# Layer 1 of a graph network: single chunks in the first places, pairs by rank behind them, and the closing steps of a block inside the loop

**Profile.** One profiled execution on the slowest core, in us unless ns is written; L12 is line 12 of the kernel. 1 busy time (PEld: TensorE's weight loads), 2 busy tenths in 40 slices (PEclk: granted clock), 3 DMA queues, 4 the chain that ended last, 5 costly groups with the idle time before them and its releaser, 6 DMA issues.

```text
span 2839.5 us, 26510 instructions
## 1 busy us (share of the span) xinstructions
PE 1957.0 (69%) x8140; PEld 1453.6 (51%) x8140; DVE 1512.9 (53%) x3166; ACT 650.2 (23%) x1234; POOL 2045.5 (72%) x2157
## 2 busy tenths in 40 slices
PE   7895566788878888879878555565565565565554
PEld 6884445565555565556555344444444444444443
DVE  6774767787778777777775332223223223222225
ACT  4633323434343434443422000000000000000004
POOL 5845777777777777777772677777777777777773
PEclk9996677888888988898899778668768767867866
DMA  7456555656565665666552533333333333333332
GB/s 226 185 188 230 145 146 149 181 163 183 170 176 166 181 181 167 172 174 181 166 158 78 160 104 105 105 104 104 105 104 104 104 105 104 104 105 104 104 104 86
DMA packets 168505, 403.13 MB, mean 142 GB/s; under 512 B 49741, under 2 KB 75820, under 8 KB 160682
## 3 DMA queue, kind: packets, MB, share of 16 engines
q0 software_dynamic: 95312, 261.58, 33.7%
q1 hardware_dynamic: 73050, 139.85, 14.1%
HBM read 325.41 MB, written 75.86 MB: 141 GB/s over the span
## 4 chain that ended last, share of the span: by engine, by line
POOL 51%; issue 18%; PE 16%; DVE 10%; ACT 2%; DMA 2%; DVEq 0%; POOLq 0%; ACTq 0%; SPq 0%
POOL Z L881 50%; PE PB L1932 6%; PE PB L1884 4%; PE PB L2043 3%; DVE Z L1400 3%; DVE ACC L1372 2%; DMA Z<-tab,KI 2%; PE PB L2007 1%; PE PB L2048 0%; DVE ERM L1381 0%; POOL Z L834 0%; ACT L1652 0%; DVEq L1348 0%; ACT OHZ L1703 0%; PE PB L2046 0%
## 5 line engine op out<-in xcount | busy, mean ns | idle before, releaser
L881 POOL DMA_INDIRECT Z<-tab,KI x1963 | 1871.6, 953 | 664.9 <-issue 590.9
L1932 PE MATMUL PB<-Z,OHZ 128*128 128x260 f32 (+1 forms) x3926 | 1202.3, 470 | 525.9 <-DMA Z<-tab,KI 394.8
L1932 PEld LDWEIGHTS PB<-Z,OHZ 128*128 128x128 f32 x3926 | 913.3, 240 | 761.4 <-DMA Z<-tab,KI 414.8
L1372 DVE TENSOR_TENSOR ACC<-ACC,PB 128x260 f32 (+1 forms) x997 | 421.3, 423 | 910.7 <-PE PB L1932 893.3
L1833 ACT ACTIVATE ACC<-ACC 128x256 f32<-128x256 f32 x20 | 6.2, 400 | 1222.9 <-DVE ACC L1372 1222.9
L1400 DVE TENSOR_TENSOR Z<-Z,PB 128x2048 f32<-128x2048 f32 (+1 forms) x125 | 283.9, 2271 | 0.0
L2043 PE MATMUL PB<-w,ht 128*128 128x512 f32 x480 | 266.4, 718 | 1.8 <-ACT ht L1762 1.8
L2007 PE MATMUL PB<-pick,ERM 128*128 128x16 f32 (+1 forms) x504 | 112.1, 372 | 170.7 <-DVE ERM L1381 170.7
L2007 PEld LDWEIGHTS PB<-pick,ERM 128*128 128x128 f32 (+1 forms) x504 | 108.7, 327 | 183.7 <-DVE ERM L1381 183.7
L2043 PEld LDWEIGHTS PB<-w,ht 128*128 128x128 f32 x480 | 110.5, 237 | 135.6 <-issue 133.0
L1722 ACT ACTIVATE OHZ<-OHZ,kid 128x4096 bf16<-128x4096 bf16 (+1 forms) x32 | 115.7, 3616 | 214.9 <-DMA OHZ<-dlt 214.9
(11 more groups left out here) (353 smaller groups left out, 1545.7 us busy)
## 6 DMA issues: line engine op xcount, KB each, us to landing
OHZ<-dlt SPq DMA_DIRECT2D x31, 1024.0 KB
Z<-tab,KI POOLq DMA_INDIRECT x1963, 2.8
tab<-st SPq DMA_DIRECT2D x120, 256.0 KB, 3.0
tab<-Z SPq DMA_DIRECT2D x24, 1040.0 KB, 4.2
TD<-typ SPq DMA_DIRECT2D x31, 256.0 KB
tab<-Z SPq DMA_DIRECT2D x5, 1024.0 KB, 8.4
xn<-xb SPq DMA_DIRECT2D x30, 128.0 KB, 2.2
X<-xn SPq DMA_DIRECT2D x6, 640.0 KB, 9.4
```

What stands on the lines that cost most here:

```text
L881: pool.indirect_dma_start(to, None, tab, at).then_inc(d_fe[g % 2][part(g, k) * layer], 16)
L1372: dv.tensor_tensor(a, a, bank(done + i)[:, 0:width], ALU.add).wait_op(*previous, "sem-ge").then_inc(*o.of(s_add))
L1932: last = pe.matmul(p, OH[:, slot, k + i, :], rows_, start=(i == 0), stop=(i == n - 1))
```

**Starting point.**

- median of 3 runs: 2839.13 us (2837.69 to 2842.33)
- the profiled execution: 2841.21 us, its span 2839.5 us
- busy in the span: POOL 2045.5, PE 1957.0, DVE 1512.9, ACT 650.2 us
- `L881`, the indirect DMAs of both layers: 1963, mean 953 ns
- mean granted TensorE clock: 0.804

**Reference program.**

```python
def _L1_gnn_ref(node_feats, src, dst, edge_types, basis, comp, loop_w, h_bias, ln_gamma, ln_beta):
    W = jnp.einsum('rb,bio->rio', comp, basis)
    h_all = jnp.einsum('ni,rio->nro', node_feats, W)
    msgs = h_all[src, edge_types]
    agg = jax.ops.segment_sum(msgs, dst, num_segments=node_feats.shape[0])
    rgcn_out = agg + node_feats @ loop_w + h_bias
    h = jax.nn.gelu(rgcn_out + node_feats, approximate=False)
    mu = jnp.mean(h, axis=-1, keepdims=True)
    var = jnp.mean(jnp.square(h - mu), axis=-1, keepdims=True)
    return (h - mu) * jax.lax.rsqrt(var + LN_EPS) * ln_gamma + ln_beta
...
x = x + _L1_gnn_ref(h, ..., src, dst, edge_type_8, ...)
```

**Change tried.** The single chunks take places 1 to 31, in the first group; place 0 stays empty and is not fetched. The pairs take places 32 to 967, in order of rank. A table `ENDS` says for each few ranks which group must have been added (`ready`), at which group VectorE takes mean and variance (`at`), and at which it scales and adds to x (`then`). Gelu and the root are ScalarE's as before; the shares of TensorE, ScalarE and GpSimd in the scaling and the addition go away, and VectorE does them in two operations a block. A store waits for its block alone. The table of boundaries (`end61`, `base61`) is built for the new order, and a table of keys (`ROWKEY`) that nothing read is no longer made.

```diff
-GROUPS1 = [(k, min(G, SLOTS - k)) for k in range(0, SLOTS, G)]
-UNITS = [(k, 2) for k in range(0, TWOS, 2)] + [(k, 1) for k in range(TWOS, SLOTS)]
-ENT = 2 * NB + 1
+END1 = G + TWOS
+GROUPS1 = [(k, min(G, END1 - k)) for k in range(0, END1, G)]
+UNITS = [(k, 1) for k in range(G - (SLOTS - TWOS), G)] + [(k, 2) for k in range(G, END1, 2)]
+ENT = 2 * NB + 3
+ENDS = [(3 * i, 3 * i + 3, 3 * i + 4, 3 * i + 5, 3 * i + 6) for i in range(8)] + [
+    (24, 26, 27, 28, 29), (26, 27, 29, 29, None), (27, NB, 30, None, None)]
...
+        def absent(k):
+
+            return k < UNITS[0][0]
...
+        def added_by(g):
+
+            return NPAIR + units_before(GROUPS1[g][0] + GROUPS1[g][1])
...
             for b in range(NB):
                 t = block_rows(sp, SYE, b, out)
-                if alone(b):
-                    sp.wait_ge(s_ap, so_far(b, True))
-                else:
-                    sp.wait_ge(s_pl, so_far(b, False))
+                sp.wait_ge(s_pl, b + 1)
                 sp.dma_start(t, X[0:t.shape[0], b, :]).then_inc(d_out, 16)
...
-            pool.wait_ge(s_eg, NG)
-            pool.tensor_scalar(ROWKEY[:, :], ERM[:, :], 4.0 * D, None, ALU.mult).then_inc(*o.of(s_rk))
...
-            for b in range(NB):
-                if not alone(b):
-                    pool.wait_ge(s_first, so_far(b, False))
-                    pool.tensor_tensor(X[:, b, :], X[:, b, :], ACC[:, ROW0 * b:ROW0 * b + D], ALU.add).then_inc(*o.of(s_pl))
...
+            def stats(a, b):
+
+                for r in range(a, b):
+                    dv.wait_ge(s_ge, r + 1)
+                    dv.wait_ge(*o.last())
+                    dv.bn_stats(st6[:, r, :], ACC[:, ROW0 * r:ROW0 * r + D]).then_inc(*o.of())
+                    dv.wait_ge(*o.last())
+                    dv.bn_aggr(mv[:, r, :], st6[:, r, :]).then_inc(*o.of())
+                dv.wait_ge(*o.last())
+                dv.tensor_scalar(ve[:, a:b], mv[:, a:b, 1], 1e-5, None, ALU.add).then_inc(*o.of(s_ve))
+
+            def scaled(a, b, no):
+
+                dv.wait_ge(s_sd, no)
+                dv.wait_ge(*o.last())
+                dv.reciprocal(rs[:, a:b], sd[:, a:b]).then_inc(*o.of())
+                for r in range(a, b):
+                    t = ACC[:, ROW0 * r:ROW0 * r + D]
+                    dv.wait_ge(*o.last())
+                    dv.scalar_tensor_tensor(t, t, mv[:, r, 0:1], gamma, ALU.subtract, ALU.mult).then_inc(*o.of())
+                    dv.wait_ge(*o.last())
+                    dv.scalar_tensor_tensor(X[:, r, :], t, rs[:, r:r + 1], X[:, r, :], ALU.mult, ALU.add).then_inc(*o.of(s_pl))
+
             dv.wait_ge(s_own, NB)
             for g in range(len(GROUPS1)):
-                for n in (2, 1):
-                    units = [u for u in units_of(g) if UNITS[u][1] == n]
-                    for i in range(0, len(units), 16):
-                        load_units(units[i:i + 16])
-                        for u in units[i:i + 16]:
-                            add(u, D, NPAIR)
+                units = units_of(g)
+                for i in range(0, len(units), 16):
+                    load_units(units[i:i + 16])
+                    for u in units[i:i + 16]:
+                        add(u, D, NPAIR)
                 if g < NB:
                     if g == 0:
                         dv.wait_ge(d_back, 6 * 16)
                     dv.tensor_tensor(X[:, g, :], X[:, g, :], shift, ALU.add).then_inc(*o.of())
                 if g + 2 < len(GROUPS1):
                     onehot(g + 2)
...
-            stats(0)
-            stats(10)
...
+                for i, (a, b, ready, at, then) in enumerate(ENDS):
+                    if g == then:
+                        scaled(a, b, FIN + NB + i)
+                    if g == at:
+                        stats(a, b)
+            for i, (a, b, ready, at, then) in enumerate(ENDS):
+                if at is None:
+                    stats(a, b)
+                if then is None:
+                    scaled(a, b, FIN + NB + i)
...
+            ac.activation(dn4[:, 0, 0:1], ones[:, 0:1], ACT.Gelu).then_inc(*o.of())
+            for i, (first, end, ready, at, then) in enumerate(ENDS):
+                ac.wait_ge(s_add, added_by(ready))
+                for r in range(first, end):
+                    t = ACC[:, ROW0 * r:ROW0 * r + D]
+                    ac.activation(t, t, ACT.Gelu).then_inc(*o.of(s_ge))
+                root(first, end, FIN + NB + i)
```

More of the change, by code:

```diff
@@ L17 @@
 TWOS = (SLOTS - NB) // 2 * 2
-GROUPS1 = [(k, min(G, SLOTS - k)) for k in range(0, SLOTS, G)]
-UNITS = [(k, 2) for k in range(0, TWOS, 2)] + [(k, 1) for k in range(TWOS, SLOTS)]
-ENT = 2 * NB + 1
-BY_SP = []
-BY_ACT = []
+END1 = G + TWOS
[4 more added lines that the diff above has]
+    (24, 26, 27, 28, 29), (26, 27, 29, 29, None), (27, NB, 30, None, None)]
 ER, EC = 125, 960
@@ L33 @@
 F32, I32, BF16, FR = mybir.dt.float32, mybir.dt.int32, mybir.dt.bfloat16, mybir.dt.float32r
-U8 = mybir.dt.uint8
 UPPER = -4096
@@ L48, in program @@
     tab1 = nc.dram_tensor("tab1", [NB * 128 * NREL, D], F32).ap()
-    bytes1 = tab1.rearrange("(o r) f -> o (r f)", o=1).bitcast(U8)
     w1d = nc.dram_tensor("w1d", [128, 2, 2048], F32).ap()
@@ L99, in program @@
         MR = OHZ[0:48, 7360:7872].rearrange("p (g h k) -> p g h k", g=4, h=4)
-        er3_at = nc.sbuf_base
         ER3 = sb("ER3", [128, 3, NB * 32], BF16)
@@ L142, in program @@
         H0 = sb("H0", [128, 2, D])
-        sm = sb("sm", [128, 2, NB])
         io30 = sb("io30", [128, NB])
@@ L171, in program @@
         TYB = ERM[:, 512:1024].bitcast(BF16).rearrange("p (t e) -> p t e", e=128)
-        erg_at = nc.sbuf_base
         ERG = sb("ERG", [128, G // 2, 96], BF16)
@@ L196, in program @@
         RV = sb("RV", [1, 2, 128])
-        mk_at = nc.sbuf_base
         MK = sb("MK", [1, 6, 128])
-        ROWKEY = over("rowkey", [128, KT * 128], I32, er3_at)
-        QROWS = [over(f"qs{i}", [128, D], F32, erg_at + 1024 * i) for i in range(3)] + \
-                [over(f"qa{i}", [128, D], F32, mk_at + 1024 * i) for i in range(3)]
         MA = sb("MA", [128, 6, KT])
@@ L341, in program @@
             sem(f"s_{n}") for n in ("z", "fx", "mx", "zr", "xr", "wt", "fm1", "ff", "ef"))
-        s_sr, s_pair, s_add, s_acc, s_o1, s_ge, s_id, s_ap, s_pl = (
-            sem(f"s_{n}") for n in ("sr", "pair", "add", "acc", "o1", "ge", "id", "ap", "pl"))
-        s_nmean, s_sq, s_sg, s_first = (sem(f"s_{n}") for n in ("nmean", "sq", "sg", "first"))
+        s_sr, s_pair, s_add, s_acc, s_o1, s_ge, s_pl = (
+            sem(f"s_{n}") for n in ("sr", "pair", "add", "acc", "o1", "ge", "pl"))
+        s_sg = sem("s_sg")
         o_dve, o_act, o_pool = (sem(f"o_{n}") for n in ("dve", "act", "pool"))
@@ L368, in program @@
         d_out = sem("d_out")
-        d_q = [sem(f"d_q{i}") for i in range(6)]
-        s_rk, d_rows = sem("s_rk"), sem("d_rows")
+        d_rows = sem("d_rows")
         NG = len(GROUPS)
@@ L452, in landed, with rows1 @@
             return d_fe[g % 2][k], before + sum(16 * (part(i, c) == k) for i in range(g % 2, g + 1, 2) for c in range(GROUPS1[i][1])
-                                               if not direct(GROUPS1[i][0] + c))
+                                               if not absent(GROUPS1[i][0] + c))
         def part(g, c):
             return c // 4 if g == len(GROUPS1) - 1 else c // 8
[L459 to L467, removed]
+        def absent(k):
+            return k < UNITS[0][0]
         def rows0(g):
             return FE[:, g % 2, 0:GROUPS[g][1], :]
[L473 to L495, removed]
+        def rows1(g, k):
+            return FE[:, g % 2, k, 0:D]
+        def added_by(g):
+            return NPAIR + units_before(GROUPS1[g][0] + GROUPS1[g][1])
         def finished_in(g):
@@ L521, in block_rows @@
             return t[bass.ds(at[0], 128)]
[L523 to L529, removed]
         class Order:
@@ L550, in head_rows @@
                     lambda t: t.rearrange("p (h k) -> p h k", h=4)[:, :, n - 1])
-        diag = FW, BW, MX, ZR
         cgv, g0, m0, fz, fe, fm = (g4[:, i, :] for i in range(6))
@@ L770, in _ @@
             store_table(last + 2)
-            sp.wait_ge(s_rk, 1)
             for i in range(2):
@@ L777, in _ @@
             sp.wait_ge(s_own, NB)
-            sp.wait_ge(s_sc, all_scored(NG - 1))
             for b in range(0, NB, 5):
                 sp.dma_start(X[:, b:b + 5, :], xn[b:b + 5].rearrange("b p f -> p b f")).then_inc(d_back, 16)
-            for i in range(len(BY_SP)):
-                row_loads(sp, SYE, BY_SP, i, 0, 128)
             for b in range(NB):
                 t = block_rows(sp, SYE, b, out)
-                if alone(b):
-                    sp.wait_ge(s_ap, so_far(b, True))
-                else:
-                    sp.wait_ge(s_pl, so_far(b, False))
+                sp.wait_ge(s_pl, b + 1)
                 sp.dma_start(t, X[0:t.shape[0], b, :]).then_inc(d_out, 16)
@@ L876, in fetch @@
```

(106 more changed lines are left out.)

**Outcome.** Faster: a run takes 1.5% less time than it did.

| | |
|---|---|
| median after | 2797.19 us (2790.33 to 2799.88, 7 runs) |
| median before, the runs beside it | 2838.9 us (2837.54 to 2843.1, 8 runs) |
| ratio | 0.9845, 95% interval 0.9832 to 0.9858 |
| the profiled execution | 2794.57 us, its span 2792.9 us |

The account below looks back on a forecast made before the run. GpSimd's 967 gathers were taken to pace the second layer unchanged, the last add ending near 2791.9 us; a closing tail of 9.8 us instead of 47.6 takes 37.8 us away, giving 2801.3 us, between 2796 and 2811.

Parts of the forecast that it names:

- The sum of the tail: After the loop's last add: closing only the last few blocks takes 9.8 us instead of 47.6, so 37.8 us go away.
- The statistics of three blocks: In the tail on VectorE: three blocks at 0.54 us between starts, 1.6 us.
- Variance, root and reciprocal: In the tail after the statistics: 1.0 us, with the table load of 1.28 us hidden behind the statistics.
- Scaling the one block: At the start of the tail: scaling the waiting block, which already has its root, takes about 1.3 us.
- scaling the three: Late in the tail: three blocks at two operations of 0.47 us each and their gaps, 3.3 us.
- from its end to that of the span: End of the tail: issue and landing of the last store, 2.2 us, plus about 0.4.
- the number of gathers stays 967, so that loop should last as long as before: Second layer's loop, paced by GpSimd at one gather per 1.26 us: last add still ends near 2791.9 us.
- the table of keys was made in a wait of GpSimd and gives nothing back: On GpSimd: no longer making the table of keys gains no time.
- The strongest way to the other side: Second layer's loop: stores and VectorE's extra operations add 0.045 us per gather, leaving about 2845 us; chance of slower 0.02.

**Why the prediction was right about the tail and too low on the gain.**

**The main cause, stated outright.** Closing the blocks inside the loop took 38 us off the end. With the new order of places and the key operation kept, moving the closing steps into the loop (and giving the shares of the other engines in the scaling to VectorE) changes 2844.5 us to 2806.05. That is 38.4 us, with an uncertainty of a few us, since the gathers differ a little between these two as well (957 and 953 ns). The traces of the kernel before and the changed one show the size directly: from the end of the last add to the end of the span it was 47.6 us before and 9.7 after. With the changed kernel's closing steps all set behind the loop again, it took 2845.39 us, 48.2 more; that tail is 57.2 us, since VectorE then does alone what the engines had shared.

**The sum of the tail was right.** The forecast put 9.8 us after the last add, from one block's scaling, three blocks' statistics, root and reciprocal, three blocks' scaling, and a store. The trace has 9.7. It was read from single operations of the old tail (0.43 and 0.18 us of statistics, 0.47 of scaling, a table load of 1.28 that hides behind the statistics, 2.2 to land the last store). Two terms were off and cancelled, which was luck. The statistics of three blocks took 2.1 us and not 1.6: a block starts every 0.75 us and not every 0.54, because in the changed code each `bn_stats` waits for the operation right ahead of it (`o.last()`, the `bn_aggr` of the block before), where the old code waited for the one ahead of that (`o.last(2)`). Variance, root and reciprocal took 0.7 and not 1.0. Scaling the one block took 1.4 for 1.3, scaling the three 3.1 for 3.3, and from its end to that of the span 2.5 for 2.6.

**The step that failed: "the number of gathers stays 967, so that loop should last as long as before", together with "the table of keys was made in a wait of GpSimd and gives nothing back".** The number stayed and the pace did not. The interval between gathers went from 1.2614 to 1.2514 us, and 966 of them make 9.7 us. The cause is that dead operation (GpSimd's multiplication of a float32 table by a constant into an int32 table, which nothing read), and not its own 2.77 us. Taken out of the kernel before, with nothing else changed but the waits for it, it gave back 9.9 us:

| kernel | median gather in layer 1, ns | time, us |
|---|---|---|
| before, key operation on 1,024 columns | 957 | 2838.7 |
| before, key operation on 16 columns | 957 | 2838.11 |
| before, a float32 addition there | 946 | 2828.74 |
| before, nothing there | 947 | 2828.8 |
| before with the new places, key operation kept | 957 | 2844.5 |
| changed | 946 | 2797.19 |
| changed, all closing steps behind the loop | 947 | 2845.39 |
| changed, key operation put back | 953 | 2806.05 |

The eight programs part cleanly: 953 or 957 ns with the operation, 946 or 947 without, so this isn't a difference from one build to the next.

**What was left out on the other side: the new places cost something.** Alone they measured 5.8 us more than before (ratio 1.0018, interval 1.0008 to 1.0028). The traces point to the front of the program: the first gather of layer 1 begins at 1563.1 to 1569.7 us in the four traces with the old places and at 1568.4 to 1576.0 in the four with the new. The difference is mostly there already at layer 0's first gather (234.5 to 238.4 against 237.7 to 242.0), where VectorE computes the boundaries of the places in six small operations more than before (3,172 in all instead of 3,166). Those ranges overlap, but the stretch of VectorE that computes the boundaries doesn't. From the operation that writes `bse` to the last one that writes `lo` it lasts 48.4 to 49.3 us in the four traces with the old places and 51.1 to 52.2 in the four with the new. Before and after:

```profile
130.38 0.19 DVE L1076 TENSOR_TENSOR bse<-stt 128x30 f32<-128x30 f32 x1
...
179.01 0.17 DVE L1053 TENSOR_SCALAR lo<-lo 128x8 f32<-128x8 f32 x1
```

```profile
130.44 0.19 DVE L1025 TENSOR_TENSOR bse<-stt 128x30 f32<-128x30 f32 x1
...
181.50 0.17 DVE L1003 TENSOR_SCALAR lo<-lo 128x8 f32<-128x8 f32 x1
```

So this stretch is some 3 us longer. That it is what the new places cost, and where the rest of the 5.8 us lies, is argued and not shown: no run took those operations alone.

**The three parts.** Along the chain of kernels they are + 5.8 us for the places, - 38.4 for closing in the loop and - 8.9 for the key operation, differences of medians with an uncertainty of a few us each. Such a chain always ends at the last kernel's median, so its sum proves nothing. A sum from separate sources tests it: 2838.7 before, + 5.8 with the new places alone, - 9.9 with the key operation taken out of the kernel before, - 37.8 for the tail in the two traces, gives 2796.8, and 2797.19 was measured. The forecast had the tail alone; the other two parts together are worth 3 to 4 us more by the medians, and about 6 are missing by the ratio.

**The strongest way to the other side did not come.** It was that VectorE's extra operations and the stores slow the gathers by 0.045 us each. The changed kernel's timeline shows how little came of it:

```profile
1980.01 0.95 POOL L834 DMA_INDIRECT Z<-tab,KI  x1 [0.30 <-issue]
...
1981.15 0.48 DVE L1566 SCALAR_TENSOR_TENSOR X<-ACC,rs,X 128x256 f32<-128x256 f32 x1
1981.26 1.19 POOL L834 DMA_INDIRECT Z<-tab,KI  x1 [0.30 <-issue]
1981.67 0.48 DVE L1564 SCALAR_TENSOR_TENSOR ACC<-ACC,mv,PB 128x256 f32<-128x256 f32 x1
```

The gather at 1981.26 begins while VectorE adds a scaled block to x, and takes 1.19 us instead of 0.95. Of the 967 gathers five last over 1 us, and their intervals are 1.06 us too long in all. All five begin 0.11 to 0.22 us after such an addition began. Another 14 gathers begin while the operation before it runs (`L1564`, whose second large input, gamma, lies in PSUM), and take 0.94 or 0.95 us. The Trainium skill, "GPSIMD Engine Reference", the table of section 1 (the row on SBUF interfaces), says that GpSimd shares its way to SBUF with VectorE and contends with VectorE's instructions that have two inputs in SBUF. That operation has two, ACC and x, so the trace agrees. It costs 1.06 us here.

**What to carry to other kernels.**

When a loop is paced by one engine's instructions, work of the other engines behind the loop is worth its full time if it can be put inside; for this the order of the data has to let results finish one after another, even where that order alone gains nothing. Then read the pace itself from both traces, not only the count: 10 ns on each of 967 instructions was as much as the whole tail that is left. And take out dead operations on the pacing engine even where they stand in a wait, since what they cost may come later, as it did here with one kind of operation (a float32 addition in its place cost nothing).

**What the runs showed of the hardware that was not expected.**

A single multiplication by a constant with float32 input and int32 output on GpSimd, of 0.25 or of 2.77 us, made each of the 967 indirect DMAs issued behind it 10 ns longer in the kernel before (957 instead of 946 or 947 ns), although a conversion of indices on the same engine and 30 us of waiting lay between. With the operation put back into the changed kernel they took 953 ns. The gathers of layer 0, ahead of it in the kernel before, were as quick as those of the kernels without it (median 946 ns from 600 us on, in the kernel before and in the changed one). A float32 addition at the same place did no such thing. The kernel before, first layer 0's gathers, then the operation and the conversion:

```profile
L881 POOL DMA_INDIRECT Z<-tab,KI x709: 940/946/1200, 599.6 to 1487.6; - x178
```

```profile
1514.09 2.77 POOL L902 TENSOR_SCALAR rowkey<-ERM 128x1024 int32<-128x1024 f32 x1
...
1537.38 1.04 POOL L904 CAST KI<-TD 128x1024 int32<-128x1024 f32 x1 [20.52 <-ACT TD L1808]
```

Two things narrow it without settling it. The conversion (`CAST`) from float32 to int32 stands right ahead of layer 1's gathers in all eight kernels, the quick ones too, so an int32 result alone isn't enough. And GpSimd had done 64 multiplications of the same opcode with a float32 result by 200.7 us, ahead of layer 0's quick gathers, though these took their factor from a tile and additions stood behind them. The Trainium skill, "GPSIMD Engine Reference", section "2.1 Instruction dispatch", describes that each of GpSimd's cores finds the code of an operation through a table and calls it, at one indirect call per instruction, and names one load of about 6 us for the first call of freshly loaded code. Neither is a cost that an earlier operation leaves on all later ones; what goes on inside GpSimd no run here shows.
